# A macaron block (routed experts, segment memory attention, routed experts): another order of the attention's matmul pieces, values written by key rows, and six weight slots with part of the shared expert inside the expert loop

### What does this kernel compute?

```python
x = x + 0.5 * ffn(layernorm(x))       # x: 2048 tokens x 256, float32
x = x + attn(layernorm(x))
x = x + 0.5 * ffn(layernorm(x))       # the same weights again

# ffn: 64 experts, top 6 by softmax, at most 32 tokens each (in token order), plus a shared expert
buf = zeros(64, 33, 256).at[expert, slot].set(x[token])
y = einsum(silu(buf @ w_gate) * (buf @ w_up), w_down)     # 256 -> 176 -> 256 per expert
out = sum over the 6 choices of weight * y[expert, slot]
out += silu(x @ sw_gate) * (x @ sw_up) @ sw_down          # shared: 256 -> 352 -> 256

# attn: 16 heads of 128, 2 sequences, 16 segments of 64 one after another
att_dot = softmax(causal(q @ k.T) / sqrt(128)) @ v        # inside the segment
att_mem = sq @ mem / (sq @ z)                             # sq, sk = elu(q)+1, elu(k)+1
mem = mem + sk.T @ (v - sk @ mem / (sk @ z));  z = z + sum(sk)
out = (beta * att_mem + (1 - beta) * att_dot) @ Wo
```

### Which lines change?

In attention `place_dots` runs at the first and the last segment of each block of four instead of the first two, `values` writes only the half of each tile that `place_dots` doesn't, in two operations of 64 partitions, and the value projection is cut into four pieces; TensorE's pieces are dealt out anew. In the feed-forward stages there are six weight slots (two of them lie over `route` and `xw`, which are dead by then), three of the twelve shared units and half of the shared down matmuls run inside the expert loop, and x goes to the accumulator before the shared sum for the upper half of the tokens; the shared half is added later by two accumulating DMAs. The loops are unrolled, and the copy to `yo` waits for the scatter before the last one.

```diff
-RING = 4
+RING = 6
+XR = 4
+EARLY = 9
+LATE_AT = 1
+ADD_AT = (7, 9)
...
+                for spare in (route, xw_flat):
+                    wg.append(spare[:, 0:NW].rearrange("p (e k i) -> p e k i", e=GE, k=KC))
...
-                    with sp.Fori(0, NG // RING - 1) as i:
-                        for r in range(RING):
-                            sp.wait_ge(down_psum, RING * i + (g0 + r + 1))
-                            load_group(RING * i + (RING + r), r)
+                    for g in range(NG):
+                        if g == RING - 2:
+                            sp.wait_ge(gw_ready, f + 1)
+                            sp.wait_ge(key_ready, 2 * (f + 1))
+                        if g == RING - 1:
+                            sp.wait_ge(table_done, 16 * (f + 1))
+                        if g >= RING:
+                            sp.wait_ge(down_psum, g0 + g - RING + 1)
+                        load_group(g, g % RING)
...
                         nc.gpsimd.indirect_dma_start(
                             out=acc[:, :], out_offset=bass.IndirectOffsetOnAxis(ap=dst_i[:, g:g + 1], axis=0),
                             in_=yo[g % 2], in_offset=None, compute_op=ALU.add).then_inc(scattered, 16)
+                        if g in ADD_AT:
+                            q = 2 + ADD_AT.index(g)
+                            pool.wait_ge(sh_sum, 8 * f + 2 * q + 2)
+                            pool.wait_ge(scattered, 16 * (g0 + g + 1))
+                            nc.gpsimd.dma_start(acc[4 * q * P:(4 * q + 4) * P, :].rearrange("(n p) d -> p n d", p=P),
+                                                x_sb[:, 4 * q:4 * q + 4, :], accum_op=ALU.add).then_inc(acc_added, 16)
+                            pool.wait_ge(acc_added, 16 * (2 * f + q - 1))
...
-                    pe.wait_ge(sh_sum, 8 * (f + 1))
+                    pe.wait_ge(sh_sum, 8 * f + 4)
+                    pe.wait_ge(sh_hid, 12 * f + EARLY)
...
-                        if not (isinstance(i, int) and c == 0):
-                            act.wait_ge(scattered, 16 * RING * i + 16 * (g0 + c))
+                        if c >= 2:
+                            act.wait_ge(scattered, 16 * (g0 + c - 1))
                         nc.scalar.copy(yo[c % 2], bank[6][:, 0:D]).then_inc(sum_ready, 1)
...
-                        nc.gpsimd.tensor_tensor(addend[r][:, t0:t0 + 4, :, :], vraw[:, :, :].unsqueeze(2).broadcast_to([P, 4, 2, DV]),
-                                                nb_head[r][:, :].unsqueeze(1).unsqueeze(1).broadcast_to([P, 4, 2, DV]),
-                                                ALU.mult).then_inc(c_v, 1)
+                        for half in range(2):
+                            rows = slice(half * SEG, (half + 1) * SEG)
+                            if half:
+                                pool.wait_ge(c_v, 8 * h + (2 * bl + 1))
+                            nc.gpsimd.tensor_tensor(addend[r][rows, t0:t0 + 4, half, :], vraw[rows, :, :],
+                                                    nb_head[r][rows, :].unsqueeze(1).broadcast_to([SEG, 4, DV]),
+                                                    ALU.mult).then_inc(c_v, 1)
...
-                    WO_AT = ((0, (3, 3)), (2, (1, 1, 2, 3, 3)), (7, (1, 1, 2, 3)), (11, (1, 1, 2, 3, 3)))
...
+                            wo_parts = 0 if first else (3, 4, 4, 5)[bl]
...
+                                if bl:
+                                    before = [[q], [k], [wo[2], v[0], scores], [v[2], v[3], keysT]]
+                                    after = [dots, [wo[0], wo[1]], [v[1]], [wo[3], wo[4], probsT]]
+                                else:
+                                    before = [[q], [k], [v[2], scores], [wo[0], wo[1], keysT]]
+                                    after = [dots, [v[0], v[1]], [v[3]], [wo[2], probsT]]
...
-                                if sub < 2:
+                                if sub in (0, 3):
```

More of the change, by code:

```diff
@@ L205, in ffn, with w_count, xg_count, unit_banks @@
                 HALF = NT // 2
-                TURNS = NG // RING
-                LEAD = 2
+                def w_count(g):
+                    per = sum(1 for k in range(NG) if k % RING == g % RING)
+                    return 64 * (f * per + g // RING + 1)
+                def xg_count(g):
+                    return 16 * (f * (NG // XR) + g // XR + 1)
+                def unit_banks(u):
+                    return (4 + 2 * (u % 2), 5 + 2 * (u % 2)) if u < EARLY else (1, 3)
+                def down_bank(q, t):
+                    return 2 + t if q < 2 else 5
                 MASKS_AT = 4
@@ L325, in shared_down @@
                             pe.wait_ge(lg_shift, 2 * (f + 1))
-                        for t in range(4):
-                            if t % 2 == 0 and q >= 1:
-                                pe.wait_ge(sh_sum, 8 * f + 2 * q - 1 + t // 2)
+                        elif q == 1:
+                            pe.wait_ge(sh_sum, 8 * f + half + 1)
+                        elif q + half > 2:
+                            pe.wait_ge(sh_sum, 8 * f + 2 * q + half)
+                        for t in range(2):
@@ new lines, in _ @@
+                    for u in range(EARLY):
+                        if u == MASKS_AT:
+                            mask_transposes()
+                        shared_unit(u)
+                        if u % 3 == 1 and u >= 3:
+                            for half in range(2):
+                                shared_down(u // 3 - 1, half)
+                    late = {c: [] for c in range(NG)}
+                    for n, u in enumerate(range(EARLY, 12)):
+                        late[LATE_AT + n].append(lambda u=u: shared_unit(u))
@@ L357, in tokensT @@
+                    for n in range(4):
+                        late[LATE_AT + 3 + n].append(lambda n=n: shared_down(2 + n // 2, n % 2))
+                    def tokensT(c):
+                        pe.wait_ge(xg_loaded[c % XR], xg_count(c))
+                        if c:
+                            pe.wait_ge(xgT_ready, g0 + c)
                         for k in range(KC):
-                            mm = nc.tensor.transpose(bank[c % 2][:, k * P:(k + 1) * P], xg[c % RING][:, k:D:KC], ident)
+                            mm = nc.tensor.transpose(bank[0][:, k * P:(k + 1) * P], xg[c % XR][:, k:D:KC], ident)
@@ L419, in _ @@
-                    for c in range(NG - RING + LEAD, NG):
-                        stages(0, c)
+                    tokensT(0)
+                    tokensT(1)
+                    gate_up(0)
+                    hiddenT(0)
+                    for c in range(NG):
+                        if c + 2 < NG:
+                            tokensT(c + 2)
+                        if c + 1 < NG:
+                            gate_up(c + 1)
+                        down(c)
+                        if c:
+                            dedup(c - 1)
+                        if c + 1 < NG:
+                            hiddenT(c + 1)
+                        for piece in late[c]:
+                            piece()
@@ L432, in _, with shared_silu @@
                                              ACT.Exp).then_inc(lg_exp, 1)
[L433 removed]
+                    def shared_silu(u):
                         cn = SCH[u % 3][1]
@@ L448, in copy_hidden, with copy_tokens @@
-                    def copy_hidden(i, c):
-                        act.wait_ge(hT_psum, RING * i + (g0 + c + 1))
+                        nc.scalar.activation(sg[u % 2][0:cn, :], bank[unit_banks(u)[0]][0:cn, :], ACT.Silu).then_inc(sh_silu, 1)
+                    for u in range(EARLY):
+                        shared_silu(u)
+                    def copy_tokens(c):
+                        act.wait_ge(xgT_psum, g0 + c + 1)
+                        nc.scalar.copy(xgT[c % 2][:, :, :], bank[0][:, 0:KC * P].rearrange("p (k t) -> p k t", k=KC)
+                                       ).then_inc(xgT_ready, 1)
@@ L468, in _ @@
-                    copy_tokens(0, 0)
-                    copy_tokens(0, 1)
-                    gate_silu(0, 0)
-                    copy_hidden(0, 0)
-                    for c in range(LEAD):
-                        stages(0, c)
-                    with act.Fori(0, TURNS - 1) as i:
-                        for c in range(LEAD, LEAD + RING):
-                            stages(i, c)
-                    for c in range(NG - RING + LEAD, NG):
-                        stages(0, c)
-                    copy_sum(0, NG - 1)
+                    copy_tokens(0)
@@ new lines, in _ @@
+                    copy_tokens(1)
+                    gate_silu(0)
+                    copy_hidden(0)
+                    for c in range(NG):
+                        if c + 2 < NG:
+                            copy_tokens(c + 2)
+                        if c + 1 < NG:
+                            gate_silu(c + 1)
+                        if c:
+                            copy_sum(c - 1)
+                        if c + 1 < NG:
+                            copy_hidden(c + 1)
```

(83 more changed lines are left out.)

311 lines of the change are left out of this document (145 added, 166 removed).

### What does the profiler show before the change?

The page is one execution under the profiler, slowest core; times in us unless marked ns, Lnnn a source line. Parts: engine busy times, 40 slices in busy tenths (PEclk is TensorE's granted clock), DMA queues, the critical chain, the costliest instruction groups (busy, mean ns, idle before and its releaser), DMA issues. The chain is left out here.

```text
span 1445.5 us, 25585 instructions
## 1 busy us (share of the span) xinstructions
PE 1164.8 (81%) x9364; PEld 927.9 (64%) x9364; DVE 782.0 (54%) x2284; ACT 569.6 (39%) x1560; POOL 473.3 (33%) x590
## 2 busy tenths in 40 slices
PE   5985553377999999999999999999999873996664
PEld 4553232356788888888888888888888652553332
DVE  6741111645766667766766766676676425841111
ACT  3111111434555555555555555555555322101111
POOL 0122222023444444444444444444434310012222
PEclk9997666678999999999999999999999996997766
DMA  9739993400000000000000000000000208629993
GB/s 269 186 106 279 227 225 71 145 0 16 14 4 20 20 2 20 20 1 19 20 2 20 20 1 20 20 1 19 20 1 5 63 5 235 186 91 243 273 257 74
DMA packets 98913, 116.25 MB, mean 80 GB/s; under 512 B 5600, under 2 KB 94704, under 8 KB 98544
## 3 DMA queue, kind: packets, MB, share of 16 engines
q1 hardware_dynamic: 89968, 93.76, 26.2%
q0 software_dynamic: 8832, 21.01, 5.4%
HBM read 98.99 MB, written 15.76 MB: 79 GB/s over the span
## 5 line engine op out<-in xcount | busy, mean ns | idle before, releaser
L1085 ACT COPY mem<-bank 128x258 f32<-128x258 f32 x240 | 90.1, 376 | 351.9 <-PE bank L952 332.0
L781 POOL TENSOR_TENSOR addend<-vraw,nb_head 128x1024 f32<-128x1024 f32 x64 | 152.4, 2382 | 181.8 <-ACT vraw L1071 181.8
L952 PE MATMUL bank<-outs,pad 128*128 128x129 f32 x960 | 153.8, 282 | 45.6 <-DVE outs L1247 45.6
L952 PEld LDWEIGHTS bank<-outs,pad 128*128 128x128 f32 x960 | 131.6, 191 | 70.6 <-issue 49.3
L942 PE MATMUL bank<-mem,sg_kq 128*128 128x129 f32 x1024 | 167.5, 286 | 10.9 <-ACT mem L1085 10.9
L806 POOL COPY outs<-outs 64x256 f32<-64x256 f32 x128 | 50.5, 394 | 373.4 <-DVE outs L1247 373.4
L942 PEld LDWEIGHTS bank<-mem,sg_kq 128*128 128x128 f32 x1024 | 145.4, 192 | 38.0 <-ACT mem L1085 19.9
L1247 DVE SCALAR_TENSOR_TENSOR outs<-bank,rden,addend 128x128 f32<-128x128 f32 x512 | 156.4, 347 | 9.3 <-DVE rden L1242 0.3
L881 PE MATMUL bank<-wv,xnT 128*128 128x128 f32 x1024 | 137.8, 279 | 6.0 <-DVE addend L1230 6.0
L798 POOL TENSOR_TENSOR pad<-neg_sk,own_half 128x256 f32<-128x256 f32 x240 | 142.1, 609 | 0.0
L1230 DVE TENSOR_TENSOR addend<-bank,rr 64x256 f32<-64x256 f32 x256 | 107.4, 419 | 62.7 <-PE bank L924 43.4
(11 more groups left out here) (156 smaller groups left out, 2110.7 us busy)
## 6 DMA issues: line engine op xcount, KB each, us to landing
wg<-in_w_gate SPq DMA_DIRECT2D x32, 704.0 KB, 10.9
wu<-in_w_up SPq DMA_DIRECT2D x32, 704.0 KB, 12.8
wd<-in_w_down SPq DMA_DIRECT2D x32, 384.0 KB, 12.7
wd<-in_w_down SPq DMA_DIRECT2D x32, 320.0 KB, 14.1
dispatch_table<-xw POOLq DMA_DIRECT2D x2, 2560.0 KB, 12.6
x_sb<-in_x SPq DMA_DIRECT2D x4, 512.0 KB, 7.2
tok_row<-slot_tokens POOLq DMA_DIRECT2D x2, 1024.0 KB, 6.5
ffn_sum<-x_sb POOLq DMA_DIRECT2D x4, 512.0 KB, 3.5
```

The lines of the kernel that those rows point to most:

```text
L781: nc.gpsimd.tensor_tensor(addend[r][:, t0:t0 + 4, :, :], vraw[:, :, :].unsqueeze(2).broadcast_to([P, 4, 2, DV]), nb_head[r][:, :].unsqueez ...
L952: mm = nc.tensor.matmul(bank[4][:, b * BM:b * BM + MV], pad[s % PADS][:, b, :], outs[s % 4][:, b, :], start=(s == 0 and b == 0), stop=True ...
L1085: nc.scalar.copy(mem[:, :, :], bank[4][:, :].rearrange("p (b c) -> p b c", c=BM)[:, :, 0:MV]).then_inc(mem_ready, 1)
```

### How long did it take before?

| What | Value |
|---|---|
| Median of 3 runs | 1438.25 us |
| Profiled execution, its own time / its span | 1447.28 / 1445.5 us |
| TensorE matmul busy | 1164.8 us (81%) |
| VectorE / ScalarE / GpSimd busy | 782.0 (54%) / 569.6 (39%) / 473.3 us (33%) |
| DMA moved | 116.25 MB, mean 80 GB/s |
| First feed-forward stage, about | 0 to 250 us |
| Attention stage, about | 250 to 1205 us |
| Second feed-forward stage, about | 1205 to 1445 us |

### What did the forecast say?

It took TensorE to bound attention and the chain of accumulating scatters, under full DMA engines, to pace the expert loop. 1438 - 28 (attention) - 30 (two expert stages) = 1380 us, 1350 to 1418 us in 8 of 10 cases.

### Did it help?

The kernel now needs 3.3% less time.

| | before | after |
|---|---|---|
| Median, same chips | 1440.15 us (1434.38 to 1449.14) | 1395.62 us (1392.64 to 1401.98) |
| Ratio | | 0.9673, 95% interval 0.9633 to 0.9713 |
| Profiled execution, its own time / its span | 1447.28 / 1445.5 us | 1401.98 / 1400.2 us |
| TensorE / VectorE / GpSimd busy | 1164.8 / 782.0 / 473.3 us | 1148.3 / 790.5 / 493.9 us |
| DMA moved | 116.25 MB | 118.50 MB |

What follows compares the result with a forecast made beforehand.

Steps and rivals of the forecast that it cites:

- 28 for attention: Attention stage: of about 45 us of TensorE waits over some 900 us, 28 us were expected to go.
- 30 for the two expert stages: Expert stages: 10 us net a stage in the loop, plus some 5 at its end; 30 us for two stages.
- Attention is bound by TensorE, and its waits at the segment chain are what can be won: Attention: TensorE idles only in a few gaps of the segment chain; waits about 45 us, of which 28 go.
- The waits come from a gap that holds only the scores, and the new order fills it: Attention: most of 38 waits fall on one segment in four; an output and a value piece go there.
- Narrower values free no TensorE time by themselves: Attention, value writes: making them narrower was given no TensorE saving of its own.
- The first group starts 14 us earlier: Start of each expert loop: shared matmuls moved away, 14 us counted, since the first gathers then become the limit.
- The work moved out of the way: Ahead of the first expert group: 3 x 4 gate and up matmuls and 24 down matmuls, 16.5 us.
- the idle stretch: DMA engines idle from 80 to 90 us: two more groups' weights load there, sparing two scatters that traffic, 6 us.
- The added DMAs cost 5 us each, 10 us a stage: Expert loop: two accumulating DMAs stand in the scatter chain, about 5 us each by its pace, 10 us a stage.
- the pace of a scatter: Expert loop: accumulating scatters run one after another and pace it, (25.3 + 101.1) / 16 = 7.9 us each.
- Fewer late loads give 11 us a stage: Expert loop: two scatters land without weight traffic, 6 us; fewer late loads free some 5 more at the end.

### Why was the prediction right, and which of its terms was not?

Forecast were 1380 us, in a range of 1350 to 1418; measured were 1395.62 us against 1440.15 before. The direction and the range hold. The sum of its terms was 58 us, 28 for attention and 30 for the two expert stages. Measured were 44.5 us, and their source is another mix: with the attention of the change alone the kernel took 1399.34 us, a ratio of 0.9672 to before, the same as that of the whole change, 0.9673. That the time lies well inside the range is in part luck: attention brought more than its 28 us, and that made up for part of the expert stages' 30.

**The main cause of the gain is the attention stage, where TensorE hardly waits any more in the chain of segments, since VectorE places its results at another point and the gaps hold more work. Its loop went from 841.5 to 810.2 us, as its waits fell from 56.5 to 12.6 us. The expert stages' changes came to about nothing:** against the kernel with the old expert code and the same attention, the two stages won 21 us ahead of their first scatters, and the loops from first to last scatter took 28 us longer, by the two added DMAs in each.

- **Attention is bound by TensorE, and its waits at the segment chain are what can be won.** Right. In the traces of the two kernels the stage went from 930.0 to 893.7 us, 36 us instead of the 28 forecast. 31.3 of them are in the loop over segments, where TensorE's waits for `outs` (what VectorE makes from the memory read) fell from 45.6 to 7.1 us and those for the memory copy from 10.9 to 5.5. The other 5 lie ahead of the first head, where kernels with the same narrow values differ by 3 us, so their cause is open.
- **The waits come from a gap that holds only the scores, and the new order fills it.** That is only one side of it. The wait also came about because VectorE answered late: half of `place_dots`, which writes the results from inside the segments (0.86 us), stood in its queue right ahead of the reciprocal that the read released. With `place_dots` moved, but the old order of TensorE's pieces and the full-width values, the loop took 817.1 us, so the new place alone brings 24.4 of the 31.3 us. With the old place, but the even order and the narrow values, it took 810.4, as in after; so the place isn't needed where the other two stand. With the new place and the narrow values the even order brings 7.8 us more (the loop takes 818.0 us with the old order): it lowers the waits for `outs` from 11.7 to 7.1 us and those for the memory copy from 10.6 to 5.5.
- **Narrower values free no TensorE time by themselves.** Nearly right: with full-width values back, VectorE waited 45.7 us for GpSimd, and the loop was 3.6 us longer.
- **The first group starts 14 us earlier.** It came out short. From the start to the first scatter it was 106.0 us with the old expert code and 96.6 with the new, and from the last read of the attention to the first scatter of the second stage 126.3 and 114.5: 9 and 12 us. The work moved out of the way was put at 16.5 us and is 21: each of the program's shared matmuls leaves two records, and the sum took one for each (three units of gate and up are 10.3 us of TensorE's time, half of the down matmuls 10.4). What the first group didn't get of it, the change itself took. The token list makes its way through DRAM beside the loads into the two new slots, 20.2 us where it took 10.9 in the first stage, and TensorE stands idle for 10.9 us until the rows come. After that it ran the first group at a granted clock of 0.51 (1.2 GHz), and from its first work on token rows to the first scatter took 14.2 us where it took 10.1 before. The prediction took the idle stretch as free for loads, and didn't ask what else needed the DMA engines just ahead of it.
- **The added DMAs cost 5 us each, 10 us a stage.** This is the step that failed. Without the four of them the kernel took 1357.82 us, ratio 0.9384, so they cost 42 us, on average 10.5 each and 21 a stage. The 5 us were to follow from the pace of a scatter, but that pace was put at 7.9 us, and it is longer still: 7.9 leaves out the gather between two scatters, and from start to start it was 9.1 us in before. And such a DMA has to wait for the scatter before it and holds up the one behind it, so it adds a turn of its own to the chain: 21.9 us from scatter to scatter in the first stage of after, where 8.9 was the pace. The gather that shares GpSimd's queue comes 18.6 us late (182.12 instead of 163.5 us), which takes more time from the next turn.
- **Fewer late loads give 11 us a stage.** Not seen with the added DMAs in place. From the first to the last scatter it took 137.3 and 142.6 us in the two stages of after, 126.9 and 124.8 with the old expert code and the new attention, and 136.9 and 128.1 in before. Without the added DMAs it took 122.2 and 116.7 us, which is 10 us a stage less than the mean of those four. As the four differ by 12 us among themselves, the term may well be right, but it isn't shown.

The Trainium skill (DMA: Bandwidth & Descriptors, Issuing engines are not separate DMA queues) says that DMAs started by different engines run on the same 16 DMA engines and interleave. The traces agree: the 8 KB store of the token list landed 1.7 us after its issue in before and 7.2 us after it in the kernel with six slots, beside loads that another engine had issued. The same page (Rules for kernel authors) wants any accumulating DMA to wait for the earlier DMA on the same bytes. The change keeps to that, and the 42 us are what the four DMAs and these waits cost together. How much of it the waits alone are isn't shown: whether the added DMAs could run beside scatters with no rows in common wasn't tried.

Three things stay open. The even order wasn't tried with both the old place and the full-width values, so it isn't shown what it brings without the narrow values. The kernel with the new attention alone is 47.5 us faster than before by the medians (40 to 55 by the interval), while the traces show 35 us of that in the attention stage and the rest in expert stages whose code is the same. And the expert stages of one kernel differ by up to 10 us from one profiled execution to the next (251.4 and 240.6 us for the same first stage), so what is left of their changes, within some 10 us either way by the intervals, can't be given a sign.

### What carries over to other kernels?

Where a wait of the bounding engine is small and regular, look at both sides of it: more work in the gap and an earlier answer from the other engine's queue can cure the same wait, and their gains don't add (24.4 us for the earlier answer alone, 31.3 for all three edits, 31.1 with the earlier answer taken out again). Before a transfer is put into a chain of dependent transfers, price it as a full turn of that chain, with whatever else shares the issuing queue, and not by its own bytes: four of them cost 42 us here, about as much as the rest of the expert changes gained. An idle stretch of the DMA engines is free for prefetch only if no small transfer on the critical path comes right before or in it: here the token list took 20.2 us instead of 10.9. And work moved out of the way of an engine helps only as far as the next input is there: here TensorE stood idle for 10.9 us and then ran at half clock.

### What did the runs show of the hardware?

- An accumulating DMA of 512 KB from SBUF to DRAM held up GpSimd's queue for 10.6 us beside weight loads and for 5.0 us later in the stage; an accumulating scatter of 128 rows gave a turn of 9.9 us beside the loads and of 4.6 us without them.
- GpSimd's product with a broadcast operand took 2382 ns at 128 partitions x 1024 and 1278 ns at 64 x 512. So two halves by partition take 0.17 us more than the whole, although together they write half as much.
- After the 10 us in which TensorE was busy for 1.56 us (70 to 80 us in after, granted clock 0.74) the next 10 us ran at a granted clock of 0.50, the lower of its two levels (1.2 GHz). The 16 records of a group's gate took 1.40 us there, and 0.80 at a granted clock of 1.00. In before TensorE was busy for 8.56 us from 80 to 90 us, at a clock of 1.00.
